# Layer 0 of a two-layer gated attention kernel: value products in one group behind the packs, up products inside, masks of single-head packs on VectorE

### Which function is being tuned?

```python
def _L0_attn_ref(x, Wq, Wk, Wv, Wo):            # H, G = 16, 4 heads and groups, D = 16
    q = (x @ Wq.T).reshape(B, S, G, rep, D)
    k = (x @ Wk.T).reshape(B, S, G, D)
    v = (x @ Wv.T).reshape(B, S, G, D)
    # bias: -slope[h] * sqrt(i - j) where j <= i, -inf elsewhere
    scores = jnp.einsum('bqgrd,bkgd->bgrqk', q, k) * scale + bias
    attn = jax.nn.softmax(scores, axis=-1)
    o = jnp.einsum('bgrqk,bkgd->bqgrd', attn, v).reshape(B, S, Hd)
    return o @ Wo.T

def _L0_ffn_ref(x, W1, W2, W3):                 # 256 -> 1024 -> 256
    hidden = jax.nn.silu(x @ W1.T) * (x @ W3.T)
    return fwht(hidden) @ W2.T
# layer 1: differential attention with 32 score heads, experts in the ffn
x = L0_attn_x
xn = _layernorm(x, axis=-1)
s = _L0_attn_ref(xn, ...)
g = _silu(_L0_ffn_ref(xn, ...))
x = x + s * g
...
```

### What does the change do?

In layer 0's units that another unit of the layer follows (0, 1, 2), all four value groups stand behind the packs, and the up products stand inside them: 18 of 24 matmuls in units 1 and 2, 6 of 12 in unit 0, and of the last six, four ahead of the turn of the maxima and two behind it. Single-head maximum packs of layer 0 lose TensorE's mask product; VectorE adds the mask in its own pass, in the form that layer 1 uses. ScalarE makes the next unit's distance strips at the unit's end instead of behind pack 3. VectorE's gate and linear halves of the tile inside a unit move to packs 5 and 9 in units 1 and 2. Key tile 2's probabilities of layer 0 get a place of their own in `hbuf`.

```diff
 UP_INSIDE = 9
+UP_BEHIND = (4, 2)
 RMS_STEPS = 17
...
 PROJ = [

...
-            return UNITS[0] <= u < U_ALL - 1
+            return u < U_ALL - 1
...
             if kt == 2 and third_apart(u):
-                return xn[0][:]
+                return xn[0][:] if layer_of(u) else hbuf[:, 12:14, :].rearrange("p a n -> p (a n)").rearrange("p (g n) -> p g n", g=G4)
             return probs[:, kt % 2, :, 0:T - P * kt]
...
         def readers_of_place(u, kt):

...
                                         k_of(u)[0:MROW, 0:w], start=True, stop=True)
-            if l == 1 and heads == 1:
+            if heads == 1:
                 last.then_inc(s_mp[k], 1)
...

...
             nc.scalar.activation(mneg[:], MX[n % 2][0:G4 * NT, 0:P], ACT.Copy,
-                                 scale=(1.0, -1.0)[layer_of(u)]).then_inc(s_mc[k], 1)
+                                 scale=-1.0).then_inc(s_mc[k], 1)
...
             n = PACKS * u + i

...
                 dve.wait_ge(turned, before(turned, turns[1 - done]))
-            l = layer_of(u)
-            if l == 1 and heads == 1:
+            if heads == 1:
                 scores = MX[n % 2][:, 0:w]
...
                                     MX[n % 2][:, 0:heads * w].rearrange("p (g n) -> p g n", g=heads),
-                                    AX.X, ALU.max, negate=(l == 0)).then_inc(s_mr[k], 1)
+                                    AX.X, ALU.max).then_inc(s_mr[k], 1)
...

...
                 nc.vector.tensor_copy(causal_bf[:], causal_f.unsqueeze(1).to_broadcast([P, G4, P])).then_inc(s_mask, 1)
-                nc.vector.memset(mask_strip[:, 0:T - P], 0.0)
-                nc.vector.tensor_copy(mask_strip[:, T - P:T], causal_f)
+                nc.vector.memset(mask_strip[:, 0:T - P], 0.0).then_inc(s_mask, 1)
+                nc.vector.tensor_copy(mask_strip[:, T - P:T], causal_f).then_inc(s_mask, 1)
+                dve.wait_ge(s_mask, so_far(s_mask, 4))
                 for i in range(PACKS):
...
                     if i % 3 == 2:

...
                     more = not last_of_layer(u)
-                    at_end = third_apart(u)
                     tile = TILE_AFTER[u]
+                    lower = u < UNITS[0]
+                    tiles = (TILE_IN[u], tile) if u in TILE_IN else (tile,)
+                    steps = [(j, half, n) for j in tiles for half in (0, 1) for n in range(UP_STEPS)]
+                    inside = len(steps) - sum(UP_BEHIND)
                     if more:
...
                             pe_max_pack(pe, u + 1, i)
-                        if more and u in TILE_IN:
-                            pe_up_between(pe, TILE_IN[u], i)
+                        if lower and more:
+                            if u:
+                                here = range(inside * i // PACKS, inside * (i + 1) // PACKS)
+                            else:
+                                here = range(i - 4, i - 3) if 4 <= i < 4 + inside else ()
+                            for n in here:
+                                pe_up(pe, *steps[n], 1)
...
                             pe_up(pe, tile, 0, i, 1)
-                        if at_end and i < UP_INSIDE:
+                        if not lower and more and i < UP_INSIDE:
                             pe_up(pe, tile, i // UP_STEPS, i % UP_STEPS, 1)
-                        if i == 3 and u not in U0 and not at_end:
+                        if i == 3 and u not in U0 and not more:
                             pe_out_turn(pe, u - 1)
-                        if i == (7, 5)[layer_of(u)] and not at_end:
+                        if not more and i == (7, 5)[layer_of(u)]:
                             pe_pv(pe, u, 0)
...
-                    if at_end:
-                        pe_up(pe, tile, 1, UP_INSIDE - UP_STEPS, 2 * UP_STEPS - UP_INSIDE)
+                    if more:
+                        if lower:
+                            pe_up(pe, tile, 1, 0, UP_BEHIND[0])
+                        else:
+                            pe_up(pe, tile, 1, UP_INSIDE - UP_STEPS, 2 * UP_STEPS - UP_INSIDE)
                         pe_max_turn(pe, u + 1)
+                        if lower:
+                            pe_up(pe, tile, 1, *UP_BEHIND)
                         if u not in U0:
                             pe_out_turn(pe, u - 1)
-                        pe_pv(pe, u, 0)
-                    if not third_apart(u):
-                        if u < UNITS[0]:
+                    else:
+                        if lower:
                             pe_pv(pe, u, 1)
-                            if more:
-                                pe_max_turn(pe, u + 1)
                             pe_up(pe, tile, 0)
                         pe_up(pe, tile, 1)
-                    for kt in range(2 if u < UNITS[0] else 1, NT):
+                    for kt in range(0 if more else 2 if lower else 1, NT):
                         pe_pv(pe, u, kt)
...
                     unit(u)

...
                         act_exps(act, u, i)
-                        if i == 8 and third_apart(u):
+                        if i == 8 and U0[1] <= u < U_ALL - 1:
                             act_tanh(act, TILE_AFTER[u])
-                        if i == PACKS - 1 and third_apart(u):
+                        if i == PACKS - 1 and U0[1] <= u < U_ALL - 1:
                             act_max_copy(act, u + 1)
...
                             act_tanh(act, 0)
-                        if i == 3 and u < UNITS[0] - 1:
-                            if u:
-                                act.wait_ge(s_pm2, so_far(s_pm2, 3 * u))
-                            act_strips(act, u + 1)
-                        if i == 6 and u in TILE_IN:
+                        if i == (4 if u < UNITS[0] - 1 else 6) and u in TILE_IN:
                             act_tanh(act, TILE_IN[u])
...
                             act_turn(act, 0, (6, 9).index(i))

...
                         act_tanh(act, TILE_AFTER[u])
+                    if u < UNITS[0] - 1:
+                        if u:
+                            act.wait_ge(s_pm2, so_far(s_pm2, 3 * u))
+                        act_strips(act, u + 1)
                     if last_of_layer(u):
...

...
                             dve_linear_half(dve, 0)
-                    if u in TILE_IN:
+                        if late and more and u in TILE_IN and i == 5:
+                            dve_gate_half(dve, TILE_IN[u])
+                        if late and more and u in TILE_IN and i == 9:
+                            dve_linear_half(dve, TILE_IN[u])
+                    if u in TILE_IN and not more:
                         dve_gate_half(dve, TILE_IN[u])
...
                         dve_bias(dve, u, PACKS - 1)
-                    if u in TILE_IN:
+                    if u in TILE_IN and not more:
                         dve_linear_half(dve, TILE_IN[u])
...
                     dve_linear_half(dve, TILE_AFTER[u])
-                    if third_apart(u) and u not in U0:
+                    if more and u not in U0:
                         dve_normalise(dve, u - 1)
...
                         dve_normalise(dve, u)

```

### What does the profiler show before the change?

The page is one execution under the profiler, slowest core; times in us unless marked ns, Lnnn a source line. Parts: engine busy times, 40 slices in busy tenths (PEclk is TensorE's granted clock), DMA queues, the critical chain, the costliest instruction groups (busy, mean ns, idle before and its releaser), DMA issues.

```text
span 2181.4 us, 33324 instructions
## 1 busy us (share of the span) xinstructions
PE 1994.8 (91%) x11874; PEld 1429.7 (66%) x11874; DVE 1410.1 (65%) x3219; ACT 884.2 (41%) x1749; POOL 683.3 (31%) x846
## 2 busy tenths in 40 slices
PE   3299999999999999999999999999999999999998
PEld 2157667586666767676675766757666676767766
DVE  5475775757755676657757577565775667655773
ACT  2243452525524254333624346252552425433352
POOL 3332441414313232233413234141441323322331
PEclk7589999999999999999999999999999999999999
DMA  7722524244231533116331262423423253311630
GB/s 259 273 58 97 181 60 112 69 137 144 71 95 59 179 117 103 43 55 204 102 99 54 83 191 72 112 68 129 139 73 96 70 175 112 95 56 59 193 98 15
DMA packets 105381, 240.48 MB, mean 110 GB/s; under 512 B 16824, under 2 KB 27064, under 8 KB 104960
## 3 DMA queue, kind: packets, MB, share of 16 engines
q1 hardware_dynamic: 85200, 173.44, 26.4%
q0 software_dynamic: 14256, 43.94, 6.7%
q10 hardware_dynamic: 5760, 20.97, 2.9%
HBM read 179.67 MB, written 57.82 MB: 109 GB/s over the span
## 4 chain that ended last, share of the span: by engine, by line
PE 73%; DVE 10%; DMA 4%; ACT 4%; issue 3%; POOL 0%; ACTq 0%; DVEq 0%; SPq 0%
PE bank L433 22%; PE bank L595 14%; PE bank L516 11%; PE bank L482 9%; PE bank L532 8%; DVE nmax L773 4%; DMA qring<-mneg 3%; PE bank L614 3%; PE bank L489 2%; DVE bank L770 1%; PE bank L542 1%; ACT probs L673 1%; ACT shared L643 1%; PE bank L495 1%; DVE probs L788 1%
## 5 line engine op out<-in xcount | busy, mean ns | idle before, releaser
L433 PE MATMUL bank<-xnT,upring 128*128 128x512 f32 (+1 forms) x2208 | 705.3, 405 | 1.3 <-DVE hbuf L810 1.3
L673 ACT ACTIVATE probs<-bank 128x512 f32<-128x512 f32 (+1 forms) x752 | 406.5, 557 | 338.2 <-PE bank L516 313.0
L773 DVE TENSOR_REDUCE nmax<-bank 128x2 f32<-128x512 f32 (+3 forms) x544 | 354.2, 658 | 205.7 <-PE bank L489 191.6
L433 PEld LDWEIGHTS bank<-xnT,upring 128*128 128x128 f32 x2208 | 404.9, 192 | 57.7 <-DVE hbuf L810 9.8
L516 PE MATMUL bank<-qring,kring 128*128 128x512 f32 (+1 forms) x880 | 367.6, 422 | 60.5 <-ACT probs L673 24.5
L482 PE MATMUL bank<-kring,qring 127*128 127x128 f32 (+3 forms) x1280 | 375.3, 347 | 22.1 <-DMA kring<-k_img 12.0
L770 DVE CUSTOM_DVE_ANT_0 bank<-bank,mask_strip 128x512 f32<-128x512 f32 (+1 forms) x512 | 320.0, 635 | 108.8 <-PE bank L482 107.7
L595 PE MATMUL bank<-wdown,hbuf 128*128 128x256 f32 x1408 | 327.5, 382 | 0.0
L482 PEld LDWEIGHTS bank<-kring,qring 127*128 127x128 f32 x1280 | 230.3, 194 | 94.2 <-DVE nmax L770 18.2
L595 PEld LDWEIGHTS bank<-wdown,hbuf 128*128 128x128 f32 x1408 | 260.2, 191 | 32.7 <-issue 1.7
L516 PEld LDWEIGHTS bank<-qring,kring 128*128 128x128 f32 x880 | 170.1, 195 | 159.1 <-ACT probs L673 59.7
(11 more groups left out here) (133 smaller groups left out, 2093.5 us busy)
## 6 DMA issues: line engine op xcount, KB each, us to landing
upring<-up_img SPq DMA_DIRECT2D x136, 512.0 KB, 3.9
upring<-up_img ACTq DMA_DIRECT2D x40, 512.0 KB, 5.4
q_img<-probs SPq DMA_DIRECT2D x32, 512.0 KB, 3.8
kring<-k_img SPq DMA_DIRECT2D x64, 256.0 KB, 3.1
qring<-q_img SPq DMA_DIRECT2D x32, 384.0 KB, 5.0
qring<-q_img SPq DMA_DIRECT2D x192, 64.0 KB, 2.0
up_img<-hbuf POOLq DMA_DIRECT2D x22, 512.0 KB, 4.2
q_img<-probs SPq DMA_DIRECT2D x32, 256.0 KB, 4.9
```

Source lines behind the costliest of these rows:

```text
L433: last = nc.tensor.matmul(out_ap, part_a(a, pa, k), part_b(b, pb, k), start=(n == 0), stop=(n == len(steps) - 1))
L673: nc.scalar.activation(pr, pr if biased else scores, ACT.Exp, scale=scale).then_inc(s_exp, 1)
L773: nc.vector.tensor_reduce(nmax[:, u % 2, g0:g0 + heads, qt], MX[n % 2][:, 0:heads * w].rearrange("p (g n) -> p g n", g=heads), AX.X, ALU.m ...
```

### What were the times without the change?

| | before |
|---|---|
| time, median of 3 runs | 2177.72 us (2177.53 to 2182.61) |
| the profiled execution's own time | 2183.14 us |
| its span | 2181.4 us |
| TensorE matmul busy (PE) | 1994.8 us, 91% |
| TensorE weight load busy (PEld) | 1429.7 us, 66% |
| VectorE busy (DVE) | 1410.1 us, 65% |
| ScalarE busy (ACT) | 884.2 us, 41% |
| GpSimd busy (POOL) | 683.3 us, 31% |
| chain that ended last | PE 73%, DVE 10%, DMA 4%, ACT 4%, issue 3% |

### What was predicted before the run?

It took TensorE to set layer 0's end, with VectorE, about 13.5 us a unit, now limiting the packs. Gains of 2.4 + 2.7 + 0.5 + 0.2 = 5.8 us a sequence, 46 over eight, less a little, gave 2135 us, range 2110 to 2162.

### What happened to the run time?

The kernel now needs 2.5% less time.

| | before | after |
|---|---|---|
| time, median | 2180.16 us (2177.53 to 2183.87, 4 runs) | 2124.95 us (2122.12 to 2127.21, 4 runs) |
| the profiled execution's own time | 2183.14 us | 2123.89 us |
| its span | 2181.4 us | 2122.2 us |

The ratio of the times is 0.9745, with a 95% interval of 0.9723 to 0.9767: 55 us faster.

A forecast was written before the change was run, and what follows sets the result against it.

The forecast's parts named there:

- the step that VectorE comes to limit the packs: Layer 0's packs: VectorE's work stays about 13.5 us a unit and now limits them, so units 1 and 2 count less.
- Units 1 and 2: forecast 1.2 us each: Layer 0's units 1 and 2: only 1.2 us gained in each, since VectorE idles while the value group runs; 2.4 us together.
- mask term: Layer 0's packs: dropping TensorE's mask product saves 0.12 us for each of 8 packs, about 1 us a unit, if TensorE limits.
- strip term: Strips behind pack 3 on ScalarE: TensorE's score pack 6 waits 0.67 us for it, a wait that goes away.
- The term for the front: Section ahead of unit 0, where its maxima are made: saves perhaps 0.5 us a sequence.
- Unit 0: forecast 2.7 us: Unit 0 from 18.7 to about 16 us: value group 0 unblocks packs, half the up products fill holes, clock may stay up.
- Unit 3: forecast 0.2 us: Layer 0's unit 3: its key tile 2 no longer waits for value group 0, saving 0.2 us a sequence.
- The other side: Rival: VectorE limits packs, then idles through the value group; 17.5 us a unit, unit 0's clock low, about 2190 us; slower 0.05.

### Why was the prediction right, and where its sizes were off?

The forecast was 2135 us within 2110 to 2162 us and faster; it measured 2124.95 us, a gain of 55 us where 43 was forecast (46 by the sum, less a little). The direction held, and so did the step that VectorE comes to limit the packs. The terms of the sum did not: the mask was priced too high in the units, the strips too low, and the up products inside units 1 and 2 at nothing. That the forecast for these units is near is in part luck, as these errors offset one another.

**The main cause.** Layer 0's packs are a ring of small waits among three engines. The change takes ScalarE's distance strips (two exponentials for the next unit, 1.13 us together) out of it, and puts more of TensorE's up products and of VectorE's work on them into it. In units 1 and 2 VectorE was busy for 9.8 us of the 12.0 between its first maximum and the turn of the maxima before; after, for 11.07 of 11.09. From its first score to the turn a unit took 12.83 us before and 11.86 after, and from the turn to the next unit 3.96 and 3.38. With the strips put back behind pack 3, and all else as changed, the kernel took 2154.10 us, a ratio to before of 0.987 instead of 0.9745: 27 us of the 55. With units 1 and 2 given their old split of up products (twelve inside and twelve behind, with VectorE's halves and the tanh as before) it took 2147.16 us, 21 us of the 55. In units 1 and 2 they cost 0.92 and 1.29 us, more together than the 1.55 us that the whole change gave there, so the shares overlap and are no split; no run put both back. With the strips back the part up to the turn is longer (12.78 us), with the old split of products the part behind it (6.28 us).

**Units 1 and 2: forecast 1.2 us each, measured 1.55.** The forecast took a mask term of about 1 us and a strip term of 0.67 us, and cut them to 1.2 because VectorE would limit the packs. That limit is what the traces show: 24 waits of TensorE for ScalarE went away, and VectorE runs through the packs without idling. The strips were priced by TensorE's wait of 0.67 us. With them put back a unit is 0.92 us longer, for they also delay a tanh that VectorE waits for, 0.78 us a unit. The wait that was read was on the engine with slack. The up products inside were given no price in these two units; with twelve instead of six of them behind the packs, and VectorE's halves with them, a unit is 1.29 us longer.

**The mask products: forecast 1 us a unit if TensorE is the limit, and counted in part.** Moved alone in the old kernel the mask gave 14 to 15 us, 0.4 us for each of units 1 and 2 and 1.0 us in the front, the stretch ahead of unit 0 where TensorE runs the down products of layer 1 and unit 0's maxima are made. Put back in the changed kernel it costs 0.2 us in each of units 1 and 2 and again 1.0 us in the front where no low clock falls into it; over the launch that is 5 us by the ratio of the times and 10 us between the times themselves. In the units VectorE's masked pass takes 0.70 us for 512 columns against 0.62 us for the plain reduction, on the engine that sets the pace, which is so busy for 0.2 to 0.3 us more a unit; of the 1 us that TensorE saves, 0.2 to 0.4 come through. In the front TensorE is the limit (busy for 23.07 of 24.00 us there in the kernel before, from 608 to 632 us of the span, and VectorE for 10.19), and there the full 8 x 0.12 = 1.0 us comes through. The term for the front was 0.5 us, half of that. It measured 1.4 us, of which 0.4 are two stretches of low clock in the old trace that are missing in the new; the old kernel with the mask moved alone had two of them as well, so they are not the mask's.

**Unit 0: forecast 2.7 us, measured 3.36.** The forecast named value group 0 in the packs, holes for up products, and the clock. Putting the group back among the packs makes unit 0 1.0 us longer at the mean of eight; moving its six inner up products behind makes it 1.15 us longer; putting the strips back 1.86 us, the largest of the three, and the forecast did not count the strips in unit 0 at all. Each of these means holds the low clock and the late transfers of its one execution. Taken only where unit 0 has the same mean granted clock, 0.89 to 0.90, and no wait of over 1 us for the maxima, it is 15.57 us long in the changed kernel and 16.57 to 16.59 with the strips back, so about 1.0 of the 1.86 us is the strips' own.

The clock did not stay up, it stayed up more often: the time at the lower of its two levels, 1.2 of 2.4 GHz, fell from 44.4 us to 13.7 us from 135 us of the span on, was 34.1 us with the six up products behind, and 44.4 us again with the strips back. Two windows of the changed kernel, unit 0 of the third and of the fourth sequence, show what one stretch at the lower level is worth: the first is 15.57 us long at a mean granted clock of 0.89, the second 14.43 us at 1.00.

```profile
619.08:634.65 15.57, 13.99 (x75) 8.70 (x75) 12.57 (x33) 8.30 (x16) 6.73 (x6) 0.89 0.15 46
870.08:884.51 14.43, 12.83 (x75) 7.24 (x75) 12.28 (x33) 8.18 (x16) 6.73 (x6) 1.00 0.16 51
```

Ahead of the fall TensorE waits for VectorE in the packs of unit 0: up to the fall at 625.7 us it is busy for 5.04 of 6.62 us. But in the fourth sequence it is busy for 5.03 of the same 6.62 us, and no fall follows. So this trace does not show what decides whether the clock falls. The record of the granted clock holds two values, 1.0 and 0.5; a 128x512 product takes 0.40 us at the one and 0.63 at the other. The Trainium skill, "TensorE: Matmul & The Clock Gate", Part 1, says that the gate passes half or all of the pulses, and that activity releases the throttle; the trace agrees on the two levels. By that rule the fuller packs help unit 0 twice, once by the work moved and once by the clock.

**Unit 3: forecast 0.2 us, measured nothing** (12.44 and 12.45 us). The step was that its key tile 2 no longer waits for value group 0. TensorE's one wait for ScalarE in this unit, 0.45 us at its last score pack, is the same before and after in all eight sequences, so the new place of key tile 2 took no wait away.

**The other side.** The rival forecast was that VectorE, with two more passes ahead of the last maximum, would make TensorE wait at the turn, and that VectorE would then stand idle during the value group, for 2190 us. VectorE does limit the packs, but with the strips away it wastes nothing in them, and the four up products ahead of the turn cover its last pass: at the turns of units 0 to 2 TensorE waited for it 7 times before, 1.4 us in all, and at none after. With those four moved behind in units 1 and 2 it waited 0.3 us there each time. Of VectorE's work only some 11 us stand ahead of the turn; the rest (the second gate and linear halves, the normalising) runs beside the value group, so its 13.45 us and the value group's 4 did not add up.

**What stays open.** The new place for key tile 2's probabilities was not undone alone, nor were VectorE's halves at packs 5 and 9 and the earlier tanh without the up products that they belong to, nor the turn of the outputs of the unit before, which also moved from pack 3 to the unit's end. What makes the clock fall in some sequences and not in others is open. Why some units wait over 1 us for the row of negated maxima, whose transfer lands 1.8 us after its issue at the median and 5.3 us at the longest, was not followed up.

### What carries over to other kernels?

When several engines hand packs to one another through two banks, find the engine that has no idle time inside the packs, and price a disturbance by what that engine loses, not by the wait that the busiest-looking engine shows. Work that nobody in the packs needs (here two exponentials for the next unit) belongs where its engine is idle anyway, and moving it may be worth more than a product taken from the main engine: 1.13 us of ScalarE work moved gave 0.9 us in units 1 and 2, eight mask products taken from TensorE 0.2 to 0.4 us. And TensorE's work belongs in the stretch that VectorE paces rather than behind it: six up products moved in among the packs, with VectorE's part, gave 1.3 us. Before moving a cost from one engine to another, see which of the two sets the pace in each stage: the same mask gave its full 1.0 us in a stage bound by TensorE and a fifth of it in one paced by VectorE.

### What did the runs show of the hardware that had not been expected?

VectorE's masked maximum is two records in the trace, the pass and a read of the accumulator of 0.14 us, and with it the pitch for 512 columns is 0.70 us, where plain reductions follow one another at 0.62 us. The Trainium skill, "VectorE: DVE Perf Modes", section "Two Vector instructions with no wait between them", says that an operation which also writes out its accumulator is two instructions; the trace agrees, as its `DVE_READ_ACCUMULATOR2_ANT` rows show.

In the changed kernel units 1 and 2 repeat to 0.05 us over eight sequences, while unit 0 takes 14.43 to 16.73 us in one launch, by whether a stretch of low clock (1.14 us), a late transfer of the negated maxima (a wait of 1.03 or 1.42 us behind it) or both fall into it. A single sequence would have given the wrong size for unit 0.
